# A vision tower kernel on one core: comb's transposes, the first expert products, TensorE's turns and the second half's statistics put in another order

## What was changed

- The four `ttmp` products of the second half move from VectorE to GpSimd, as two operations over all four tiles. VectorE's `low_rows(0)` moves into `norm(h, 1)`, behind the variance. ScalarE takes the second half's deviation ahead of `mixed_weights`, and its `norm_rows` ahead of `high_w1(6, 8)`.
- TensorE transposes `comb` behind the turning of the first gathered rows; ScalarE copies it out behind `high_x(0)`. The filler products around it are 13, 8 and 5 in place of 10, 8 and 4.
- The product from `wtab` and all four `base` stand in turn 2, behind the first `down` and the first half of `up`; the product goes to bank b7 in place of b4.
- Turns 3 to 13 are written out ahead of the loop, which starts at `SURE` = 7 in place of 2. `turn` there is the same, without its `bases`.
- VectorE takes the second `low_x` ahead of `features`, and adds `base` 0, 1 and 2 ahead of block 1's `take_h` and `base` 3 behind it.
- `hb` is stored in four parts, each as soon as its `add_base` is done.

```diff
@@ -55,6 +55,7 @@
 FAR = 2 * TOP * TOKENS
 PAIRS = E // 2
 BR = E
+SURE = TOP * TOKENS // P // 2 - 1
 
 
 AH, AL, BH, BL = range(4)
@@ -340,11 +341,11 @@
                 sp.dma_start(rows_last[E + r:E + r + 1, :].rearrange("r (b n) -> r b n", n=PLACES),
                              z[:, r, :]).then_inc(S["d_feat"], 16)
 
-            for f in range(2):
-                sp.wait_ge(S["v_out"], 2 * f + 2)
-                sp.dma_start(out[f * HT:(f + 1) * HT].rearrange("(t p) d -> p t d", p=P),
-                             hb[:, half[f], :]).then_inc(S["d_base"], 16)
-            sp.wait_ge(S["d_base"], 32)
+            for q in range(TILES // 2):
+                sp.wait_ge(S["v_out"], q + 1)
+                sp.dma_start(out[q * 2 * P:(q + 1) * 2 * P].rearrange("(t p) d -> p t d", p=P),
+                             hb[:, 2 * q:2 * q + 2, :]).then_inc(S["d_base"], 16)
+            sp.wait_ge(S["d_base"], 16 * (TILES // 2))
 
 
         @block.gpsimd
@@ -386,6 +387,15 @@
             for i, g in enumerate((gah, gal, gbb, gbl)):
                 pool.memset(g[:, VG:VGE].bitcast(F32), 0.0).then_inc(S["p_clear"], 1)
                 pool.wait_ge(S["p_clear"], 4 + i)
+
+            pool.wait_ge(S["v_tt"], 1)
+            pool.tensor_tensor(ttmp[:, half[1], :], g_sb[:, :].unsqueeze(1).broadcast_to([P, HALF, D]),
+                               st[:, 4, half[1]].unsqueeze(2).broadcast_to([P, HALF, D]),
+                               ALU.mult).then_inc(S["p_tt"], 1)
+            pool.wait_ge(S["p_tt"], 1)
+            pool.tensor_tensor(ttmp[:, half[1], :], ttmp[:, half[1], :],
+                               bw_sb[:, :].unsqueeze(1).broadcast_to([P, HALF, D]),
+                               ALU.add).then_inc(S["p_tt"], 1)
             low_of_pair(3, AL, P)
             low_of_pair(0, AL, P)
             low_parts(wga[:, :], wgb[:, :], gah[:, 0:VG], gal[:, 0:VG], gbb[:, 0:VG], gbl[:, 0:VG], "a_g1", "p_g1")
@@ -517,7 +527,7 @@
             for b in range(6):
                 gather(b + 4, b % 2, gid[:, b + 4:b + 5], None)
                 if b == 0:
-                    pool.wait_ge(S["d_base"], 32)
+                    pool.wait_ge(S["d_base"], 16 * (TILES // 2))
                 scatter(b, sid[:, b:b + 1], ysb[b], 16 * b if b else None)
             with pool.Fori(0, inner) as i:
                 gather(i * 2 + 10, 0, cur[:, 0:1], i * 2 + 1)
@@ -614,16 +624,16 @@
                 act.activation(tbh[0:HI, cols[f]], tbb[0:HI, cols[f]].bitcast(F32), ACT.Copy).then_inc(S["a_t"], 1)
 
             high_w1(0, 5)
-            for f in range(2):
-                deviation(f, f + 2)
-
-                act.wait_ge(S["v_nmr"], f + 1)
-                norm_rows(h, f)
-                if f == 0:
-                    high_w1(5, 6)
-                    high_rows(0, b7)
-                    mixed_weights()
-                    high_w1(6, 8)
+            deviation(0, 2)
+            act.wait_ge(S["v_nmr"], 1)
+            norm_rows(h, 0)
+            high_w1(5, 6)
+            high_rows(0, b7)
+            deviation(1, 3)
+            mixed_weights()
+            act.wait_ge(S["v_nmr"], 2)
+            norm_rows(h, 1)
+            high_w1(6, 8)
 
             act.wait_ge(S["v_h"], 2)
             act.wait_ge(S["t_sum"], 1)
@@ -731,10 +741,6 @@
                 act.activation(ohoff[:, r, :], offsq[:, i, :], ACT.Relu, bias=cst[:, C_ONE:C_ONE + 1],
                                scale=-1.0).then_inc(S["a_off"], 1)
 
-            act.wait_ge(S["p_ones"], 4)
-            for f in range(2):
-                act.wait_ge(S["pe_combT"], f + 1)
-                act.activation(rows_last[0:E, cols[f]], (b5, b6)[f][0:E, :], ACT.Copy).then_inc(S["a_combT"], 1)
             act.wait_ge(S["v_emap"], 1)
             n = act.value_load(nblk[0:1, 0:1], min_val=TOP * TOKENS // P, max_val=EVEN)
 
@@ -756,6 +762,10 @@
             act.wait_ge(S["pe_xT"], 1)
             act.wait_ge(S["p_ones"], 2)
             high_x(0)
+            act.wait_ge(S["p_ones"], 4)
+            for f in range(2):
+                act.wait_ge(S["pe_combT"], f + 1)
+                act.activation(rows_last[0:E, cols[f]], (b5, b6)[f][0:E, :], ACT.Copy).then_inc(S["a_combT"], 1)
             act.wait_ge(S["pe_up0"], 1)
             gelu(0)
             act.wait_ge(S["pe_xT"], 2)
@@ -859,10 +869,14 @@
             dve.wait_ge(S["a_g"], 1)
 
             def make_h(f):
-                for t in range(f * HALF, (f + 1) * HALF):
-                    ins = dve.scalar_tensor_tensor(ttmp[:, t, :], g_sb[:, :], st[:, 4, t:t + 1], bw_sb[:, :],
-                                                   ALU.mult, ALU.add)
-                link(ins)
+                if f == 0:
+                    for t in range(HALF):
+                        ins = dve.scalar_tensor_tensor(ttmp[:, t, :], g_sb[:, :], st[:, 4, t:t + 1], bw_sb[:, :],
+                                                       ALU.mult, ALU.add)
+                    ins.then_inc(S["v_tt"], 1)
+                    dve.wait_ge(S["v_tt"], 1)
+                else:
+                    dve.wait_ge(S["p_tt"], 2)
                 for t in range(f * HALF, (f + 1) * HALF):
                     ins = dve.scalar_tensor_tensor(h[:, t, :], tv[t][:, 0:D], st[:, 3, t:t + 1], ttmp[:, t, :],
                                                    ALU.mult, ALU.add)
@@ -905,8 +919,7 @@
             make_h(0)
             norm(h, 0, 2)
             make_h(1)
-            low_rows(0, b7)
-            norm(h, 1, 3)
+            norm(h, 1, 3, lambda: low_rows(0, b7))
             def low_heads(f):
                 dve.wait_ge(S["pe_qk"], 3 * f + 3)
                 dve.tensor_copy(q1[:, cols[f]], b5[0:HI, :])
@@ -1184,28 +1197,32 @@
             grow_chain(ON_POOL, 13)
             low_x(0)
             grow_chain(13, PLACES)
+            low_x(1)
             features()
-            low_x(1)
             middle = dve.value_load(nblk[0:1, 3:4], min_val=TOP * TOKENS // P // 2 - 4, max_val=EVEN // 2 - 4)
 
             def take_weights():
 
                 dve.wait_ge(S["pe_wtab"], 1)
-                link(dve.tensor_copy(wparts[:, :, :].rearrange("p a b -> p (a b)"), b4[:, 0:3 * BCOLS]))
+                link(dve.tensor_copy(wparts[:, :, :].rearrange("p a b -> p (a b)"), b7[:, 0:3 * BCOLS]))
                 dve.sem_inc(S["v_wslot"], 1)
                 link(dve.tensor_tensor(wslot[:, 0, :], wparts[:, 1, :], wparts[:, 2, :], ALU.add))
                 link(dve.tensor_tensor(wslot[:, 1, :], wparts[:, 0, :], wslot[:, 0, :], ALU.add))
 
             for b in range(6):
-                take_h(b, (2,) if b == 1 else ())
-                low_x(b + 2)
+                if b == 1:
+                    add_base(0)
+                    add_base(1)
+                    add_base(2)
+                take_h(b)
                 if b == 0:
+                    low_x(2)
                     take_weights()
-                if b == 0:
-                    for q in range(2):
-                        add_base(q)
-                if b == 1:
+                elif b == 1:
                     add_base(3)
+                    low_x(3)
+                else:
+                    low_x(b + 2)
                 first_y(b)
             with dve.Fori(0, middle) as i:
                 take_h(i * 2 + 6)
@@ -1434,7 +1451,7 @@
             pe.matmul(b5[:, 0:E * TILES], ones, mo, start=True, stop=True)
             pe.matmul(b5[:, 256:256 + E * TILES], cst[:, C_TRI:C_TRI + P], mo, start=True,
                       stop=True).then_inc(S["pe_rank"], 1)
-            idle_work(b1, 10)
+            idle_work(b1, 13)
             pe.wait_ge(S["a_tabr"], 1)
             pe.wait_ge(S["p_tabr"], 1)
             JT = TOP * TILES
@@ -1447,13 +1464,6 @@
                                start=(r == 0), stop=(r == JT - 1))
             mm.then_inc(S["pe_tab"], 1)
             idle_work(b1, 8)
-            pe.wait_ge(S["v_comb"], 1)
-            for f in range(2):
-                for t in range(HALF):
-                    mm = pe.transpose((b5, b6)[f][0:E, tok(t)], comb[:, f * HALF + t, :], ident)
-                mm.then_inc(S["pe_combT"], 1)
-            idle_work(b1, 4)
-
             pe.wait_ge(S["d_lo"], 16 * LOW_DMAS)
             pe.wait_ge(S["p_lo"], len(THIN_POOL))
             pe.wait_ge(S["d_bias"], 32)
@@ -1464,6 +1474,7 @@
                 return pe.value_load(emap[0:1, bass.ds(b, 1)], min_val=0, max_val=E - 1)
 
             first = expert(0)
+            idle_work(b1, 5)
             last_expert = pe.alloc_register("last_expert")
             pe.reg_mov(last_expert, first)
 
@@ -1509,6 +1520,11 @@
             pe.wait_ge(S["d_xg0"], 16)
             pe.wait_ge(S["a_vT"], 2)
             turn_x(xg[0])
+            pe.wait_ge(S["v_comb"], 1)
+            for f in range(2):
+                for t in range(HALF):
+                    mm = pe.transpose((b5, b6)[f][0:E, tok(t)], comb[:, f * HALF + t, :], ident)
+                mm.then_inc(S["pe_combT"], 1)
             up(0, first, 0, arrive=True)
```

(44 more changed lines are left out.)

## The program it belongs to

```python
h = tok(x)                                   # layernorm of 3,840 features, times W, plus b
h = h + attn(_layernorm(h, axis=-1))         # 16 x 16 scores of one image, group weights
# ffn, on x = _layernorm(h):
v = jnp.clip(x @ v_w + v_b, -V_MAX, V_MAX)
a = (-2.0 + v).astype(jnp.complex64) - 1j
G = bk_green_diag(a)                         # two recurrences over the 16 places
feats = jnp.stack([G.real, G.imag], axis=-1)
probs = jax.nn.softmax(x @ gate_w + gate_b, axis=-1)
topv, topi = jax.lax.top_k(probs, K)         # K = 2
topv = topv / jnp.sum(topv, axis=-1, keepdims=True)
comb = jnp.sum(topv[..., None] * jax.nn.one_hot(topi, E, dtype=x.dtype), axis=2)
h1 = jax.nn.gelu(jnp.einsum('bnd,edf->bnef', x, w1) + b1)
y = jnp.einsum('bnef,efd->bned', h1, w2) + b2
ffn_out = jnp.einsum('bne,bned->bnd', comb, y)
spec_out = jnp.clip(feats, -10, 10) @ out_w + out_b
return h + ffn_out + bk_scale * spec_out
```

## Baseline

| what | before |
|---|---|
| median of 3 runs | 226.31 us (226.12 to 227.02) |
| the profiled execution's own time | 226.22 us |
| its span | 224.4 us |
| TensorE busy (matmul) | 198.3 us, 88% |
| VectorE busy | 135.9 us, 61% |
| ScalarE busy | 99.8 us, 44% |
| GpSimd busy | 98.9 us, 44% |
| mean granted TensorE clock | 0.942 |
| share of the chain that ended last | PE 44%, DVE 24%, DMA 11%, ACT 7% |

### Profiler output for the unedited kernel

How to read it: one execution, slowest core, us unless ns; L and a number is a source line. 1 busy time by engine, 2 the same in 40 slices (tenths; PEclk the granted TensorE clock), 3 DMA queues, 4 the chain that set the end, 5 groups by cost and what they waited for, 6 DMA issues and landing times.

```text
span 224.4 us, 4133 instructions
## 1 busy us (share of the span) xinstructions
PE 198.3 (88%) x1170; PEld 171.7 (77%) x1171; DVE 135.9 (61%) x430; ACT 99.8 (44%) x232; POOL 98.9 (44%) x120
## 2 busy tenths in 40 slices
PE   8999999588999987888689998999999999999830
PEld 8999987156887865733368897899999999999720
DVE  3789997896588887568575443345444454544500
ACT  1355461888998754232452333333443344433300
POOL 5000017226991604187552026466566565454340
PEclk9999999959999999566999999999999999999995
DMA  5999993999246899998112023223221322332100
GB/s 192 295 307 414 311 206 58 283 262 242 49 141 143 141 98 140 335 328 370 40 38 88 2 70 49 49 35 40 40 45 26 47 51 35 41 47 32 18 6 4
DMA packets 13843, 28.71 MB, mean 128 GB/s; under 512 B 2753, under 2 KB 6815, under 8 KB 13832
## 3 DMA queue, kind: packets, MB, share of 16 engines
q1 hardware_dynamic: 8216, 20.15, 29.1%
q0 software_dynamic: 5328, 7.63, 22.6%
q10 hardware_dynamic: 288, 0.79, 0.9%
HBM read 21.42 MB, written 3.54 MB: 111 GB/s over the span
## 4 chain that ended last, share of the span: by engine, by line
PE 44%; DVE 24%; DMA 11%; ACT 7%; issue 6%; SPq 3%; POOL 2%; DVEq 0%; POOLq 0%; ACTq 0%
PE psE L1505 14%; DMA attn<-in_mult_w_dram 6%; PE psT L1498 4%; PE psT L1483 3%; PE psT L1492 2%; PE psT L1489 2%; PE psT L1493 2%; PE psT L1486 2%; DVE early L806 2%; DMA out_dram<-g_sb,sid 2%; DVE early L814 2%; DMA xg<-hn_rows,gid 2%; DVE early L800 2%; DVE bn L879 2%; PE bank L1523 1%
## 5 line engine op out<-in xcount | busy, mean ns | idle before, releaser
L1505 PE MATMUL psE<-attn,qk 128*128 x240 | 43.2, 330 | 1.0 <-DVE qk L1164 1.0
L1505 PEld LDWEIGHTS psE<-attn,qk 128*128 128x128 f32 x240 | 38.5, 190 | 2.2 <-issue 1.5
L752 ACT ACTIVATE qk<-psT 128x384 f32<-128x384 f32 x40 | 19.2, 479 | 46.2 <-PE psT L1498 46.2
L1164 DVE COPY qk<-psT 128x384 f32<-128x384 f32 x40 | 20.4, 552 | 14.3 <-PE psT L1498 14.3
L1259 PE MATMUL psT<-early,X 128*128 128x193 f32 (+1 forms) x128 | 22.2, 327 | 0.0
L1259 PEld LDWEIGHTS psT<-early,X 128*128 128x128 f32 (+1 forms) x128 | 21.1, 190 | 0.0
L1148 DVE SCALAR_TENSOR_TENSOR xal<-bank,xan 128x128 fp32r<-128x128 f32 x21 | 6.1, 291 | 21.1 <-ACT xbb L744 21.1
L1483 PE MATMUL psT<-w1p,xan 128*128 x40 | 17.5, 439 | 0.5 <-ACT xbb L744 0.5
L1498 PE MATMUL psT<-cst,qk 128*128 128x128 f32 x120 | 16.4, 273 | 0.0
L462 POOL DMA_INDIRECT xg<-hn_rows,cur x11 | 10.9, 988 | 10.3 <-DVE cur L1182 8.6
L379 POOL DMA_DIRECT2D w1p<-w1p x6 | 7.1, 1235 | 18.7 <-ACT w1p L590 18.7
(11 more groups left out here) (345 smaller groups left out, 455.9 us busy)
## 6 DMA issues: line engine op xcount, KB each, us to landing
attn<-in_w_dram SPq DMA_DIRECT2D x8, 576.0 KB, 14.2
X<-in_pixels_dram SPq DMA_DIRECT2D x6, 512.0 KB, 13.0
w1p<-in_w_dram SPq DMA_DIRECT2D x4, 768.0 KB, 8.0
w1p<-in_w_dram SPq DMA_DIRECT2D x8, 384.0 KB, 9.0
w1p<-w1p POOLq DMA_DIRECT2D x4, 768.0 KB, 13.4
attn<-in_mult_w_dram SPq DMA_DIRECT2D x6, 480.0 KB, 12.4
X<-in_pixels_dram SPq DMA_DIRECT2D x2, 384.0 KB, 9.8
w1p<-w1p POOLq DMA_DIRECT2D x2, 384.0 KB, 11.5
```

Of the source, the lines that this page charges most:

```text
L752: act.activation(hg.rearrange("p (c n) -> p c n", c=FC)[:, :, rows], (b0, b1)[part][:, 0:FH].rearrange("p (n c) -> p c n", c=FC), ACT.Gelu ...
L1164: dve.tensor_copy(hT[:, 3 * part:3 * part + 3, :].rearrange("p c n -> p (c n)"), (b2k, b3)[part][:, 0:FH]).then_inc(S["v_hgT"], 1)
L1505: mm = pe.matmul(b4[:, 0:D], hT[:, c, :], w2s[:, bass.ds(e * FC + c, 1), :], start=(c == 0), stop=(c == FC - 1))
```

## A guess before measuring

TensorE was taken to set the pace, other engines mattering only where it waits; 1.7, 1.4, 1.3 and 0.5 us sum to 4.9, taken as 4.7 for new waits: 226.3 - 4.7 = 221.6 us, between 219.8 and 223.8.

## Timing with the edit

Change in run time: -0.95%.

| what | before | changed |
|---|---|---|
| median of 14 runs each | 226.02 us | 223.76 us |
| ratio to before, 95% interval | | 0.9905 (0.9876 to 0.9934) |
| the profiled execution's own time | 226.22 us | 224.2 us |
| its span | 224.4 us | 222.1 us |
| mean granted TensorE clock | 0.942 | 0.942 |

The kernel is 2.3 us faster, a little under half of the 4.7 us forecast. The medians take in every execution; the ratios leave out the slow ones, over 1.5% above the fastest of the same kernel. The page of the changed kernel: busy time, TensorE and its clock in 40 slices, and the chain by engine.

A forecast was written before the change was run, and what follows sets the result against it.

The forecast's parts named there:

- the first one: Before the first down: first gathered rows turned as they land, comb's transposes hidden in ScalarE's copying, weight product moved; 1.7 us.
- sentence on a slower kernel: Written-out turns starve TensorE of instructions, 0.5 us in each of eleven; features give up the first 2 us; near 229 us.
- The waits for gathered rows: Expert turns: hb's last add 3 us earlier, only a quarter stored behind it; TensorE's 0.79 and 0.43 us waits go; 1.4 us.
- The ways back of the loop: TensorE's expert turns: eleven instead of one ahead of the loop save five ways back at 0.27 us; 1.3 us.
- The second half's statistics: ScalarE's 0.75 us wait for VectorE shrinks as four operations move to GpSimd and low_rows fills the wait; 0.5 us.

## Afterwards

### Why the prediction was wrong

The forecast was 221.6 us, 4.7 us less. Measured were 223.76 against 226.02 us, 2.3 us less. In the profiled executions three of the four steps came out within 0.5 us; the first one turned round. It was to win 1.7 us, and the stretch that it was about, from the table product to the second down, lost 1.4 us: the changed kernel was 1.23 us ahead at its start and 0.19 us behind at its end. Even of the 2.3 us a part may be luck: 0.80 us of it lie ahead of all changed work.

**The main cause: the first down waits for VectorE.** The step that failed is the first, 1.7 us for turning the first gathered rows ahead of comb's transposes and for taking the weight product out of the first down's way. Its reckoning followed TensorE and left out what else the diff moved in that stretch: VectorE's spectral `features` now stand behind the second `low_x`, its part in preparing the second block's gathered rows. The wait for comb (1.51 us) did go, and the third gathered rows were turned 2.06 us earlier than before, 0.80 us of it from ahead of the change. But VectorE stood idle for 2.27 us in front of the second `low_x`, whose input needs TensorE and ScalarE, then spent 2.2 us on `features` and 0.8 us more up to the next operation, and came to the hidden rows at 116.92. The first down waited 1.75 us for them, and a further 0.5 us went behind that wait, so that the second down started at 127.56 instead of 127.37. With `features` alone put back in front, that wait was gone, and the kernel took 222.16 us against 226.71 us, a ratio of 0.9774 (0.9720 to 0.9828) against 0.9905 (0.9876 to 0.9934) for the change as made. The prediction had this mechanism only in its sentence on a slower kernel, as giving up the first 2 us, and left it out of the sum.

What the place of `features` is worth shows best between two kernels that both ran comb's transposes at the full clock. From the turning of the first gathered rows to the first down, the one with `features` in front took 7.94 us (107.21 to 115.15), and the one with `features` behind and ten turns back in the loop, an edit that acts only later, took 9.51 us (108.65 to 118.16): 1.57 us. Between the two kernels with comb's transposes moved behind the second gathered rows it was 0.92 us, 6.70 us against 5.78 us from the second half of the first block's up to the first down. These are net prices, as `features` in front is not free either. In the kernel before, TensorE stood 0.72 us in the second block's up for the `low_x` behind it, a wait that the change took away.

The Trainium skill, in PSUM — Partial Sum Buffer, Engine vs sequencer instructions, says of the queues of ScalarE, VectorE and GpSimd that they are strictly first in, first out. The trace agrees: `features` had its inputs at 110.96, and started at 113.94, behind the operation that waited.

**Comb and the clock are the smaller part.** The prediction had the eight transposes fall into ScalarE's copying of the rows. At the full clock they do: in the two kernels just named they took 1.04 us, and the first up started 1.01 and 1.07 us behind the turning of the rows, against 0.88 us in the kernel before. In the profiled execution of the changed kernel they took 1.91 us, and the first up started 2.04 us behind, at a mean granted clock of 0.66 between 107 and 112 us, where the kernel before had 1.00. Each clock is one of two levels, 1.2 or 2.4 GHz. Mean busy times, granted clock and traffic of that stretch, before and changed:

```profile
core 0: us, PE busy (x) PEld busy (x) DVE busy (x) ACT busy (x) POOL busy (x), PEclk, DMA share, GB/s
...
107.00:112.00 5.00, 3.10 (x17) 1.71 (x18) 2.74 (x14) 2.28 (x7) 2.45 (x8) 1.00 0.15 40
...
107.00:112.00 5.00, 4.90 (x22) 3.67 (x21) 2.58 (x13) 3.29 (x7) 2.31 (x7) 0.66 0.17 43
```

The stretch from the rows to the first down took 10.37 us in the changed kernel, 0.86 us more than with the ten turns back in the loop at the full clock. TensorE had stood 2.28 us idle before its fillers there, but it had stood 2.25 us in that other kernel too, so the idle time alone does not decide the clock. With the transposes moved behind the second gathered rows the stretch ran at 1.00 and the first down came 1.53 us earlier. Still, the wait in front of it stayed at 1.73 us, and the ratio of 0.9894 (0.9839 to 0.9949) shows no gain: VectorE then stood 2.23 us for a scatter, and TensorE lost 1.3 us in two later turns.

**The sum of the stretch.** The first gathered rows were turned 1.32 us earlier behind the table product (7.15 us instead of 8.47 us). From there to the first down the kernel before took 10.41 us, 2.19 us of it for the weight product and two `base`, which the change moved behind the first down; the 7.94 us are 0.28 us less than the rest. That makes 1.6 us, close to the forecast. Against it stand 1.57 us for `features`, 0.86 us for the clock and 0.60 us between the first two downs, which leaves the loss of 1.4 us.

**The waits for gathered rows: right.** Forecast were 1.4 us, as the last add to `hb` and so the first scatter come earlier. Both waits of 0.79 and 0.43 us were gone, and the stretch from the second to the sixth down fell from 20.25 to 18.50 us, 1.75 us, of which 0.1 us is a way back of the loop. The sizes inside the step were off: the last add came 1.3 us earlier and not 3 us, the first scatter 1.8 us. With `hb` stored in two halves again the waits stayed away in the one execution that was run, so the smaller store was not needed; the order of the adds and of the downs is what remains.

**The ways back of the loop: right, over-sized.** Forecast were 1.3 us for five, at 0.27 us each. That was the longest of them. In the kernel before they cost 0.14 to 0.27 us where nothing else waited; between the sixth and the last down but one the change won 0.77 us, and with turns 4 to 13 back in the loop the trace was 1.1 us longer. The forecast's way to a slower kernel, 0.5 us without instructions in each written-out turn, did not show: their downs start 4.60 to 4.64 us apart. The Trainium skill gives about 108 ns for a compare-and-branch (Advanced Engine Details and Errata, Control Flow Timing); no run here shows that instruction alone.

**The second half's statistics: as forecast in the traces, not confirmed by a run.** Forecast were 0.5 us for a wait of 0.75 us that ScalarE had for VectorE. From VectorE's first products to ScalarE's first q the kernel before took 15.16 us (39.11 to 54.27) and the changed one 14.61 us (38.31 to 52.92), 0.55 us less, and 0.43 us of it were still there at the table product. Part of the wait's price was given up earlier: VectorE's small variance operation of the first half took 0.47 us beside GpSimd's new products instead of 0.17 us. With the old order and the old split of work put back, the wait of 0.75 us came back but the kernel was no slower (0.9840, 0.9776 to 0.9904). That run's profiled execution turned the first half's rows at the full clock and saved there what the wait cost, so it neither confirms the gain nor refutes it.

**What stays open.** 0.80 us of the lead in the profiled executions lie ahead of all changed work; one profiled execution of the kernel before can't tell whether that is the rule. With `features` in front the time fell by 3.0 us against the change as made, by the two ratios, and at least 1.1 us by their intervals; the traces account for 0.9 to 1.6 us, and the rest is not explained. Of the 0.60 us between the first two downs, 0.50 us lie between the first down's start and the next up: 2.42 us instead of 1.92 us, and 2.39 us where no wait stood in front of the first down. Why is not known. In three kernels (comb later, comb later with `features` in front, the store in halves) the second and the fifth scatter landed 4.3 to 5.1 us after their issue, where 3.5 us is the median of the others; why is not known either.

### What to carry to other kernels

When work changes place, list for every in-order engine what now stands behind what. `features` in front of the second `low_x` cost TensorE a wait of 0.72 us, and behind it, where it had to sit out VectorE's own wait of 2.27 us, a wait of 1.75 us. Price a repeated cost by the mean of its rows and not by the longest. A lead won early need not last: with comb's transposes later TensorE was 1.55 us ahead of the changed kernel at the second down and 0.21 us at the last but one, after two scatters had landed late. And compare two traces only where their clocks agree: the same eight transposes took 1.04 us or 1.91 us.

### What the runs showed of the hardware

- The granted clock of the same instructions can differ from one profiled execution to the next: five kernels give TensorE the same instructions up to comb's transposes, and these took 1.91 us in three of them (the changed one, the store in halves, the old statistics) and 1.04 us in two (`features` in front, ten turns back in the loop). Between 109 and 112 us the clock was 0.64 in the changed kernel and 1.00 with `features` put back in front, while that execution alone ran 122 to 130 us at 0.57, where its second down took 3.45 us instead of 2.12.
- A loop's way back on TensorE cost 0.14 to 0.18 us up to 175 us and 0.26 to 0.30 us after that, in the kernel with the ten turns back in the loop.
- A small VectorE operation was slower beside GpSimd: the variance of 128x4 elements took 0.47 us while GpSimd ran a product over 128x768 elements (41.41 to 43.21 us), and 0.17 us in the two kernels that had that product on VectorE.
- VectorE's first products, in work that no kernel changed, began at 39.11 us in the kernel before and at 37.92 to 38.42 us in the seven others, as much of a difference as one term of the sum.
